# A two-stage network block on eight cores: token products over 128 partitions, idle products between the steps, and a new order of steps

## The diff under test

Operands of the token products (qkv, query, fc1, proj) get 128 partitions of which the upper 32 are zeros (cleared by GpSimd at the start, and by VectorE for those that share memory with the convolution's matrices), and the products contract all 128. The tiny product ahead of each "conv" step becomes one of the idle tile. RESTS puts 60 idle products of 512 columns into the opening, and each fwd, conv, back and pair step in slots 0 to 8 gets one such product in its own bank ahead of it (58 steps). The wait for the group averages has a semaphore of its own. PARTS and the order of steps within a slot change on all engines.

```diff
 
 
 
-KEEP_FIRST, KEEP_LAST = 16, 2
-KEEP = dict(mean=4, var=3)
-
-
-def kept(steps):
-
-    return [s for step in steps for s in ([("keep", KEEP[step[0]])] if step[0] in KEEP else []) + [step]]
-
-
-
-def opening():
+KEEP_FIRST = 16
+IDLE_WITH = dict(fwd=1, conv=1, back=1, pair=1)
+
+
+def opening_steps():
 
 
     fwd, setup, conv = forward(0), [("setup", p) for p in range(5)], conv_parts(0)
...
+RESTS = {0: 3, 1: 4, 2: 1, 3: 4, 4: 2, 6: 6, 13: 2, 15: 1, 16: 8, 19: 6, 23: 2, 31: 3, 32: 6, 34: 1, 38: 1, 44: 2, 49: 1, 51: 3, 54: 1, 56: 1, 57: 1, 62: 1}
+
+
+def opening():
+
+    return joined([[("keep", RESTS[i]), step] if i in RESTS else [step] for i, step in enumerate(opening_steps())])
 
 
 FILL_GAPS = tuple(range(12))
 PARTS = [
-    (forward(1)[9:], 10, 0.6),
-    (stats("in", 1), 2, 0.4),
+    (forward(1)[9:], 0, 0.2),
+    (stats("in", 1), 0, 1.4),
     (gn_steps("in", 1), 9, 3.2),
-    ([("pet", 1)], 21, 0.4),
-    (conv_parts(1), 24, 0.4),
-    (quads(["back"], 1), 29, 2.8),
-    (stats("mid", 1), 38, 3),
-    (gn_steps("mid", 1), 61, 3.8),
-    (stats("in", 2), 6, 3.6),
-    (stats("in", 3), 44, 1.6),
-    (gn_steps("in", 2), 54, 2.8),
-    (gn_steps("in", 3), 57, 3.6),
-    ([("pet", 2)], 69, 4.2),
-    (forward(2), 46, 0.8),
-    (conv_parts(2), 75, 2),
-    (pairs(2), 103, 0.2),
-    (stats("mid", 2), 115, 2.4),
-    (stats("mid", 3), 154, 10.2),
-    (gn_steps("mid", 2), 145, 1.4),
-    (gn_steps("mid", 3), 225, 3.2),
+    ([("pet", 1)], 19, 1.4),
+    (conv_parts(1), 23, 0.2),
+    (quads(["back"], 1), 29, 2),
+    (stats("mid", 1), 34, 4.6),
+    (gn_steps("mid", 1), 61, 4.6),
+    (stats("in", 2), 5, 2.8),
+    (stats("in", 3), 43, 1.4),
+    (gn_steps("in", 2), 37, 3.2),
+    (gn_steps("in", 3), 54, 4),
+    ([("pet", 2)], 74, 4.6),
+    (forward(2), 48, 1.8),
+    (conv_parts(2), 77, 2),
+    (pairs(2), 101, 0.2),
+    (stats("mid", 2), 114, 3.8),
+    (stats("mid", 3), 154, 11.6),
+    (gn_steps("mid", 2), 139, 4.2),
+    (gn_steps("mid", 3), 225, 3.4),
 ]
 PLACED = sorted(((int(first + every * i), step) for steps, first, every in PARTS for i, step in enumerate(steps)),
                 key=lambda x: x[0])
@@ -253,17 +253,30 @@
             rows, ring, cols = late_parts[name]
             return late[0:rows, late_end[name] - ring * cols:late_end[name]].rearrange("p (r f) -> p r f", r=ring)
 
-        xn, hid, o_sq, oT, w_qa, v_q = [late_part(name) for name in ("xn", "hid", "o_sq", "oT", "w_qa", "v_q")]
+        padded = {}
+
+        def sb_padded(name, shape, dt=F32):
+
+            padded[name] = sb(name, [128, *shape], dt)
+            return padded[name][0:C]
+
+        def late_padded(name):
+
+            padded[name] = late_part(name)
+            return padded[name][0:C]
+
+        hid, o_sq, v_q = [late_part(name) for name in ("hid", "o_sq", "v_q")]
+        xn, oT, w_qa = [late_padded(name) for name in ("xn", "oT", "w_qa")]
         circ_start = late_end["xn"] - TILE
         circ = late[0:CTOK, circ_start:circ_start + C * S].rearrange("p (c h) -> p c h", c=C)
         pe_c = sb("pe_c", [C, S])
         pe_s = sb("pe_s", [C, B, SECOND])
         u_s = sb("u_s", [CTOK, 2, CONV_CH])
-        w_qkv_hi, w_qkv_lo = sb("w_qkv_hi", [C, 3 * C], F32R), sb("w_qkv_lo", [C, 3 * C], F32R)
-        w_1_hi, w_1_lo = sb("w_1_hi", [C, HIDDEN], F32R), sb("w_1_lo", [C, HIDDEN], F32R)
+        w_qkv_hi, w_qkv_lo = sb_padded("w_qkv_hi", [3 * C], F32R), sb_padded("w_qkv_lo", [3 * C], F32R)
+        w_1_hi, w_1_lo = sb_padded("w_1_hi", [HIDDEN], F32R), sb_padded("w_1_lo", [HIDDEN], F32R)
         w_qT = sb("w_qT", [C, C])
         w_2p_hi, w_2p_lo = sb("w_2p_hi", [128, HM, C], F32R), sb("w_2p_lo", [128, HM, C], F32R)
-        w_p = sb("w_p", [C, C])
+        w_p = sb_padded("w_p", [C])
         vecs = sb("vecs", [C, 5])
         b_1 = sb("b_1", [128, HM])
         b_2 = sb("b_2", [C, 1])
@@ -285,7 +298,7 @@
         w_1 = xs[:, 0, 0:HIDDEN]
         w_qkv = xs[:, 1, 0:3 * C]
         xn_t = sb("xn_t", [TOK, CH * C])
-        xn_hi, xn_lo = sb("xn_hi", [C, SPLIT_RING, TILE], F32R), sb("xn_lo", [C, SPLIT_RING, TILE], F32R)
+        xn_hi, xn_lo = sb_padded("xn_hi", [SPLIT_RING, TILE], F32R), sb_padded("xn_lo", [SPLIT_RING, TILE], F32R)
         k_hat = sb("k_hat", [TOK, CH * C])
         a_acc = sb("a_acc", [C, C])
         a_bd = sb("a_bd", [C, C])
@@ -328,9 +341,9 @@
 
             return [p_root[0:TOK, 3 * KH * i + used.start:3 * KH * i + used.stop] for i in range(3)]
 
-        s_ident, s_vecs, s_const, s_circ = sem("s_ident"), sem("s_vecs"), sem("s_const"), [sem(f"s_circ{r}") for r in range(CIRC_PIECES + 1)]
+        s_ident, s_ones, s_vecs, s_const, s_circ = sem("s_ident"), sem("s_ones"), sem("s_vecs"), sem("s_const"), [sem(f"s_circ{r}") for r in range(CIRC_PIECES + 1)]
         s_setup_pe, s_setup_dve, s_setup_act, s_setup_pool = [sem(f"s_setup_{e}") for e in ("pe", "dve", "act", "pool")]
-        s_memset = sem("s_memset")
+        s_memset, s_pad = sem("s_memset"), sem("s_pad")
         s_load = [[sem(f"s_load{i}_{p}") for p in range(len(PIECES))] for i in range(B)]
         s_store = sem("s_store")
         s_gn_st, s_gn_mv, s_gn_mean, s_gn_far, s_gn_e, s_gn_var, s_gn_ve, s_gn_a, s_gn = [
@@ -624,13 +637,15 @@
 
                 if last_in_bank[step] is not None:
                     pe.wait_ge(*emptied(last_in_bank[step]))
+                if step[0] in IDLE_WITH and not is_early(step) and in_first_slots(step):
+                    keep_clock(bank_of[step], IDLE_WITH[step[0]])
                 return bank_of[step]
 
             def gn_mean(norm, i):
@@ -670,7 +685,7 @@
                         pe.wait_ge(s_circ[-1], 32)
                 if g == 0 and CONV_CH * p % CIRC_CH == 0:
                     pe.wait_ge(s_circ[CONV_CH * p // CIRC_CH], 32)
-                pe.matmul(dst[0:C, 0:1], ident[0:C, 0:C], ident[0:C, 0:1], start=True, stop=True)
+                pe.matmul(dst[:, 0:1], idle[:, 0:128], idle[:, 0:1], start=True, stop=True)
                 for k in range(CONV_CH):
                     for h, r in enumerate(COLUMNS):
                         c = CONV_CH * p + k + (HALF * h if g in ALONE else 0)
@@ -707,7 +722,7 @@
             def to_tokens(n):
                 if due(n):
                     if n == 0:
-                        for done_by, steps in SETUP_DONE:
+                        for done_by, steps in [*SETUP_DONE, (s_pad, len(padded) - 2)]:
                             pe.wait_ge(done_by, steps)
                     pe.wait_ge(s_xs, n + 1)
                     wait(pe, s_norm, n)
@@ -739,8 +754,8 @@
                         pe.wait_ge(s_xn_lo, n + 1)
                     wait(pe, s_kv, CH * n + k - 1)
                     t, r = slice(TOK * k, TOK * k + TOK), n % SPLIT_RING
-                    split_product(p_qkv[k % 2][0:TOK, 0:3 * C], xn_hi[:, r, t], xn_lo[:, r, t],
-                                  w_qkv_hi[:], w_qkv_lo[:]).then_inc(s_qkv, 1)
+                    split_product(p_qkv[k % 2][0:TOK, 0:3 * C], padded["xn_hi"][:, r, t], padded["xn_lo"][:, r, t],
+                                  padded["w_qkv_hi"][:], padded["w_qkv_lo"][:]).then_inc(s_qkv, 1)
@@ -762,11 +777,13 @@
 
             def query(n):
                 if due(n):
+                    if n == 0:
+                        pe.wait_ge(s_pad, len(padded))
                     pe.wait_ge(s_wqa, image(n) + 1)
                     dst = bank_for(("query", n))
                     for k in range(CH):
-                        mm = pe.matmul(dst[0:TOK, C * k:C * k + C], xn[:, n % XN_RING, TOK * k:TOK * k + TOK],
-                                       w_qa[:, image(n) % 2, :], start=True, stop=True)
+                        mm = pe.matmul(dst[0:TOK, C * k:C * k + C], padded["xn"][:, n % XN_RING, TOK * k:TOK * k + TOK],
+                                       padded["w_qa"][:, image(n) % 2, :], start=True, stop=True)
                     mm.then_inc(s_qa, 1)
 
             def fc1(n, m):
@@ -777,8 +794,8 @@
                         pe.wait_ge(s_wqa, B)
                     wait(pe, s_silu, HM * n + m - (n >= TAIL))
                     h, r = slice(128 * m, 128 * m + 128), n % SPLIT_RING
-                    split_product(hid_bank(n, m)[:, 0:TILE], w_1_hi[:, h], w_1_lo[:, h],
-                                  xn_hi[:, r], xn_lo[:, r]).then_inc(s_fc1, 1)
+                    split_product(hid_bank(n, m)[:, 0:TILE], padded["w_1_hi"][:, h], padded["w_1_lo"][:, h],
+                                  padded["xn_hi"][:, r], padded["xn_lo"][:, r]).then_inc(s_fc1, 1)
 
             def out_to_channels(n):
                 pe.wait_ge(s_ohat, n + 1)
@@ -805,7 +822,7 @@
             def proj(n):
                 if due(n):
                     pe.wait_ge(s_oT_sb, n + 1)
-                    pe.matmul(out_bank(n)[0:C, 0:TILE], w_p[:], oT[:, n % OT_RING], start=False, stop=True).then_inc(s_proj, 1)
+                    pe.matmul(out_bank(n)[0:C, 0:TILE], padded["w_p"][:], padded["oT"][:, n % OT_RING], start=False, stop=True).then_inc(s_proj, 1)
```

(84 more changed lines are left out.)

## The computation

```python
# x: (32, 96, 56, 56) float32
x = x + _L0_conv_ref(_gn(x), weight, bias, meta_pe)
x = x + _L1_conv_ref(_gn(x), qkv_w, proj_w, proj_b, ln_g, ln_b, fc1_w, fc1_b, fc2_w, fc2_b)

# _gn: group norm over 32 groups of 3 channels
# _L0_conv_ref: add meta_pe, repeat the rows (circular), depthwise conv with a 56x1 kernel, add bias
def _L1_conv_ref(x, qkv_w, proj_w, proj_b, ln_g, ln_b, fc1_w, fc1_b, fc2_w, fc2_b):
    C, NH, HD, EPS = 96, 8, 12, 1e-05
    B, Cc, H, W = x.shape
    L = H * W
    xs = jnp.transpose(x, (0, 2, 3, 1)).reshape(B, L, Cc)
    mu = jnp.mean(xs, axis=-1, keepdims=True)
    var = jnp.mean((xs - mu) ** 2, axis=-1, keepdims=True)
    xn = (xs - mu) / jnp.sqrt(var + EPS) * ln_g + ln_b
    mid = jax.nn.silu(xn @ fc1_w + fc1_b) @ fc2_w + fc2_b
    mid = mid.reshape(B, L, NH, HD).transpose(0, 2, 1, 3)
    qkv = (xs @ qkv_w).reshape(B, L, 3, NH, HD).transpose(2, 0, 3, 1, 4)
    q, k, v = (qkv[0], qkv[1], qkv[2])
    q = q / jnp.linalg.norm(q, axis=-1, keepdims=True)
    k = k / jnp.linalg.norm(k, axis=-1, keepdims=True)
    attn = jnp.einsum('bhld,bhle->bhde', k, v)
    o = 0.5 * v + 1.0 / math.pi * jnp.einsum('bhld,bhde->bhle', q, attn)
    o = o / jnp.linalg.norm(o, axis=-1, keepdims=True)
    o = o + mid
    o = o.transpose(0, 2, 1, 3).reshape(B, L, Cc)
    o = o @ proj_w + proj_b
    return jnp.transpose(o, (0, 2, 1)).reshape(B, Cc, H, W)
```

## Baseline

| | us |
|---|---|
| median of 3 runs | 442.13 (434.23 to 456.36) |
| the profiled execution | 433.92 |
| its span, slowest core (6) | 432.1 |
| TensorE busy | 398.0 (92%), weight loads 336.2 |
| VectorE / ScalarE / GpSimd busy | 302.9 / 244.9 / 221.8 |
| mean granted TensorE clock, core 6 | 0.803 |

### Profiler output for the unedited kernel

One profiled execution on the slowest core, in us unless ns is written; L12 is line 12 of the kernel. 1 busy time (PEld: TensorE's weight loads), 2 busy tenths in 40 slices (PEclk: granted clock), 3 DMA queues, 4 the chain that ended last, 5 costly groups with the idle time before them and its releaser, 6 DMA issues.

```text
span 432.1 us, 8752 instructions; the slowest of 8 cores (424.8 to 432.1 us)
## 1 busy us (share of the span) xinstructions
PE 398.0 (92%) x2911; PEld 336.2 (78%) x2911; DVE 302.9 (70%) x1013; ACT 244.9 (57%) x627; POOL 221.8 (51%) x313
## 2 busy tenths in 40 slices
PE   7898958999979999799989999999999999788996
PEld 3786847988969999587868887878888887567774
DVE  7456467688693537977876788887777776676663
ACT  2401554134743213347757888778888787556783
POOL 0000123043364214176976989888988988534252
PEclk9555555555665556959979999999999999999999
DMA  7993000000000000000000003000003000004011
GB/s 186 240 214 94 0 1 2 2 2 0 2 1 2 2 3 0 0 2 0 2 1 2 1 2 112 2 2 2 2 2 112 2 0 2 0 2 127 17 33 49
DMA packets 4736, 13.24 MB, mean 31 GB/s; under 512 B 1444, under 2 KB 2916, under 8 KB 4292
## 3 DMA queue, kind: packets, MB, share of 16 engines
q1 hardware_dynamic: 4692, 12.69, 11.5%
HBM read 7.87 MB, written 4.82 MB: 29 GB/s over the span
## 4 chain that ended last, share of the span: by engine, by line
PE 62%; DVE 10%; ACT 9%; POOL 9%; issue 8%; DMA 1%; SPq 0%; POOLq 0%; ACTq 0%; DVEq 0%
PE p_qkv L732 4%; PE p_conv L768 3%; PE p_qkv L733 3%; PE p_qkv L734 3%; PE p_conv L677 3%; PE p_tok L752 3%; PE p_hid L677 3%; PE p_out L808 3%; PE p_tok L718 2%; PE p_out L677 2%; PE p_ch L727 2%; DVE x L988 2%; POOL hid_lo L483 2%; PE p_out L732 2%; PE p_out L733 2%
## 5 line engine op out<-in xcount | busy, mean ns | idle before, releaser
L483 POOL TENSOR_TENSOR hid_lo<-late,hid_hi 128x448 fp32r<-128x448 f32 x47 | 54.3, 1156 | 39.6 <-ACT hid_hi L1250 39.4
L1243 ACT ACTIVATE late<-p_hid,b 128x448 f32<-128x448 f32 x73 | 46.8, 642 | 46.8 <-PE p_hid L734 46.0
L1343 POOL TENSOR_TENSOR ln_r<-ln_ve,pool_k 112x4 f32<-112x4 f32 x28 | 28.3, 1009 | 59.0 <-DVE ln_ve L1016 58.9
L1236 ACT ACTIVATE first<-p_qkv 112x192 f32<-112x192 f32 x112 | 37.4, 334 | 24.2 <-PE p_qkv L734 17.2
L1250 ACT CAST hid_hi<-late 128x448 fp32r<-128x448 f32 x84 | 48.2, 573 | 2.4 <-PE p_out L734 1.0
L1352 POOL TENSOR_TENSOR xn_lo<-late,xn_hi 96x448 fp32r<-96x448 f32 x28 | 31.9, 1138 | 32.8 <-ACT xn_hi L1220 31.7
L732 PE MATMUL p_qkv<-w_qkv_lo,xn_hi 96*112 96x288 f32 x112 | 44.2, 395 | 4.6 <-ACT first L1237 3.4
L1095 DVE TENSOR_TENSOR late<-p_conv,late 112x384 f32<-112x384 f32 x28 | 15.6, 558 | 35.2 <-PE p_conv L768 35.2
L733 PE MATMUL p_qkv<-w_qkv_hi,xn_hi 96*112 96x288 f32 x112 | 38.1, 340 | 0.0
L734 PE MATMUL p_qkv<-w_qkv_hi,xn_lo 96*112 96x288 f32 x112 | 38.0, 339 | 0.0
L1237 ACT COPY first<-p_qkv 112x192 f32<-112x192 f32 x112 | 35.9, 321 | 0.0
(11 more groups left out here) (218 smaller groups left out, 1088.2 us busy)
## 6 DMA issues: line engine op xcount, KB each, us to landing
x<-in_x SPq DMA_DIRECT2D x12, 336.0 KB, 14.3
out<-x SPq DMA_DIRECT2D x3, 1176.0 KB, 5.6
late<-in_circ SPq DMA_DIRECT2D x4, 294.0 KB
late<-in_circ SPq DMA_DIRECT2D x2, 588.0 KB
out<-x SPq DMA_DIRECT2D x7, 168.0 KB, 2.0
x<-in_x SPq DMA_DIRECT2D x4, 168.0 KB, 15.4
first<-in_fc_w SPq DMA_DIRECT2D x2, 144.0 KB, 8.0
const<-in_consts SPq DMA_DIRECT2D x1, 108.0 KB, 6.7
```

The costliest lines, as they stand in the source:

```text
L483: ops.tensor_tensor(hid_lo[:, m], hid[:, m], hid_hi[:, m].bitcast(F32), ALU.subtract).then_inc(s_hid_lo[m], 1)
L1236: nc.scalar.activation(sqr[:, k, :], src[0:TOK, 0:2 * C], ACT.Square, scale=ROOT_SCALE)
L1243: nc.scalar.activation(hid[:, m], hid_bank(n, m)[:, 0:TILE], ACT.Silu, bias=b_1[:, m:m + 1]).then_inc(s_silu, 1)
```

## A guess before measuring

It took the kernel as bound by TensorE, at half clock where the change acts. Savings of 13, 3, 10 and 3 us make 29, discounted to 19 for the clock: 434 minus 19 is about 415 us, range 398 to 435.

## Timing with the edit

Change in run time: -8.5%.

The changed kernel takes 397.94 us (median of 4, 397.09 to 398.67), the kernel before 438.84 us in the same comparison (434.23 to 456.36): ratio 0.915, 95% interval 0.911 to 0.919, a gain of 37 us. Ratios and intervals in this document leave out slow executions, over 1.5% above the fastest of the same kernel or with one die longer at a lower clock, which here are 442.13 and 456.36 us of the kernel before. The profiled execution took 397.09 us, its slowest core 395.3.

What follows compares the result with a forecast made beforehand.

Steps and rivals of the forecast that it cites:

- the stretch from 11 to 88 us: Opening and first slots: TensorE busy 66 us, but loads run until about 36 us and VectorE has 47; 10 us saved.
- the slots at the full clock: From slot 10 on, 242 to 421 us: TensorE works 95% of the time, the change only reorders steps; nothing counted.
- the late convolution: 132 to 168 us, TensorE full at half clock: 36 us becomes 18 plus twelve idle products and waits; about 13 saved.
- The fillers (the idle products): 60 in the opening, 58 in the first slots: 0.39 us each, half at full clock; should help hold 2.4 GHz.
- 88 to 116 us gives 3: Stretch from 88 to 116 us: VectorE is busy 23.2 of 28 us, which leaves 3 us to save.
- The falls of the clock at 124 and 184 us: At 124 and 184 us the clock falls; the change may give 3 us there.
- The clock would hold in two thirds of the stretch: Where the change acts, 56-row products remain the bulk of the convolution, so the saving of 29 us becomes 19.
- GpSimd's clears delay the first shift: At the start GpSimd clears some 14,500 columns, 14 us, so the first shift may come 1 or 2 us later.
- The way to the other side: Clock stays at 1.2 GHz, 118 idle products cost 46 less 11 us: about 465, or 445; slower by over 2% 0.12.

## Looking back

### Why the prediction had the direction and only part of the cause

The forecast was 415 us (398 to 435), faster with a chance of 0.74. The kernel took 397.94 us, ratio 0.915, at the very edge of the range. It won 37 us by the ratio, 41 by the medians, where 19 were forecast. It is in part luck that the time still lies at the edge: the forecast had 10 us for the stretch from 11 to 88 us, which gave 4, and nothing for the slots at the full clock, where the order of the last slots alone gave 5.5.

**The main cause of the 37 us is that TensorE runs the late convolution (37.8 us before, 23.3 after), and then the slots around it, at 2.4 instead of 1.2 GHz; and one line that the forecast did not speak of is enough by itself to lift the late convolution, and gives 16.5 us**: the one-column product ahead of each of the 24 convolution steps, formerly float32 over a 96x96 matrix, now a bf16 product of the idle tile. With this line alone changed in the kernel before, the time fell from 435.27 to 418.79 us (ratio 0.962, 0.957 to 0.968). With it put back in the new order, without zero rows and without added idle products, the time rose from 407.9 to 423.0. The line's own time is the smaller part: these products cost TensorE 10.1 us before and 4.6 with the line changed. The remaining 11 us come from the clock, which was 0.50 throughout the late convolution on every core before, and with the line changed rose inside it on every core, on the slowest within the fourth of its twelve steps. What about the small product does it, its shorter stay (0.14 against 0.30 to 0.41 us), its one bf16 instruction in place of two float32 ones, or its full 128 partitions, was not separated.

That the line is enough does not show that the changed kernel needs it. There all eight cores are at full clock from 102 us on, ahead of the late convolution at 118 to 120, and where the old product stood in the new order, the two cores of the trace that entered at full clock kept it. The changed kernel with the old small product alone put back was not run, nor the kernel before with zero rows and idle products and the old small product.

Added in this sequence, the new order then takes the time from 418.8 to 407.9, zero rows and idle products from 407.9 to 397.9. In another sequence the shares differ: with the small product, zero rows and idle products but the old order the kernel took 413.4, so the order is then worth 15.5.

Point by point:

- *TensorE bounds the stages that run at half clock, so the late convolution would fall from 36 us to 18 plus fillers, 13 saved.* Right in size: 37.8 us became 23.3, granted clock 0.50 to 1.00. The cause given was incomplete: it was put down to zero rows and to the idle products at the bank turns. Without those 58 products the kernel takes 398.0 us, the same; and without the zero rows and all the fillers the late convolution still rises to full clock in its middle. Both runs have the new small product; whether zero rows and fillers would do it beside the old one is open.
- *The fillers (the idle products) cost 0.39 us each at half clock or half of that, and keep the clock up.* The 0.39 is a mean over 16 products in which the clock rose, at 6.5 us, so the price at half clock is above it; at the full clock one was followed by the next product after 0.22 us. They come out even in the slots (398.0 against 397.9 us). In the opening they pay: without those 60 the kernel took 404.5 us. But not where the forecast had its 10 us: slot 0 begins at 54.7 us, at 55.8 before, though the granted clock of the opening rose from 0.50 to 0.87, and the whole stretch from 11 us to just behind the convolution of image 1 fell from 79 to 75. They pay in slots 2 to 4, where without them five of eight cores take 33.6 to 34.7 us at 0.70 and with them all take 29.7 at 0.94; by what path is open.
- *88 to 116 us gives 3.* Too low. From just behind the convolution of image 1 to the late convolution, 40.2 us became 33.9. In slots 2 to 4, which overlap this stretch, the zero rows make 4.6 us on the slowest core, and with 96 partitions put back the whole kernel took 402.7 us: with 96 partitions the granted clock there was 0.65 on five of eight cores, with 128 it was 0.94 on all.
- *The falls of the clock at 124 and 184 us give 3.* Behind the late convolution nothing came: from its end to slot 12, 42.1 us became 41.8.
- *Nothing for the slots at full clock, since there the change only reorders.* This term was put at nothing, and it failed. The order of the last slots alone is worth 5.5 us: with the old one put back the kernel takes 403.4 us, and TensorE again waits 2.1 us for the attention output's copy ahead of the projection and 1.0 us for the normalised keys. Slots 10 to 14 gave another 6.5 us on the slowest core (53.2 to 46.7) and 1.4 to 3.0 on the others. In them, before, TensorE of the slowest core stood 1.60 us behind a norm step that held up VectorE, and ran at 1.2 GHz for nearly 7 us from then on:

```profile
219.07 0.99 PE L808 MATMUL p_out<-late,w_p 96*96 96x448 f32 x2
221.66 0.86 PE L718 MATMUL p_tok<-const,xs 96*112 96x96 f32 x4 [1.60 <-DVE a_acc L1085]
...
226.39 0.57 PE L733 MATMUL p_out<-hid_hi,w_2p_hi 128*96 128x448 f32 x1
...
228.71 0.36 PE L732 MATMUL p_hid<-xn_lo,w_hi 96*128 96x448 f32 x1
```

- *The clock would hold in two thirds of the stretch, so 29 becomes 19.* The mean granted clock went from 0.80 to 0.96. The discount was made for a doubt about the 56-row products of the convolution, and the same 56-row products run at 1.00 behind the idle small product, and behind the old one too on the two cores that entered at full clock.
- *GpSimd's clears delay the first shift by 1 or 2 us.* Right, and free: they ended at 13.1 us, its first real step moved from 13.2 to 15.0, and slot 0 still came earlier.
- *The way to the other side, 445 to 465 us with the clock left at 1.2 GHz.* Nothing of it came. Its own terms (434 and 46 less 11) make 469, not 465.

The Trainium skill, "TensorE: Matmul & The Clock Gate", Part 1, says that the half-rate clock is the default and that sustained activity releases it. By that rule alone the clock should not have stayed at half rate in two stretches of before in which TensorE is recorded busy the whole time, 88 to 116 us (28.00 of 28.00, clock 0.51) and 132 to 168 us (36.00 of 36.00, clock 0.50). It rose only at the very end of the first and not at all in the second, and the measurement decides. The same page, Part 2, "Step-by-step: what each phase is for", says that loading a matrix takes a time that doesn't depend on its row count. The trace agrees: the loads of qkv's 112 columns took 177 ns in the mean over 96 rows and 176 ns over 128, and the products follow each other every 0.13 us at the full clock in both.

### What to carry to other kernels

Where TensorE shows full busy and a granted clock of 0.50, look first for what runs badly between the products, down to helpers of one column: a float32 product with a matrix load of its own ahead of 32 small ones cost 16.5 us in the kernel before. Of the 118 fillers, taking 60 out of the changed kernel cost 6.5 us and taking the other 58 out cost nothing. Put such lines under test one by one, and look at every core, since the slowest decides and cores with the same program can differ in the clock; a change that comes as fillers, padding and a new order can win most by its smallest line. Count the reordering of a stage that is already at the full clock too: its waits (5.5 us in the last slots) show in the list of waits before the change.

### What the runs showed of the hardware

- A stage can be stable at either clock. With the new order and the old small product, 14 of the 48 cores of six executions took 403.6 to 405.6 us and 34 took 417.6 to 421.7, with the same instructions. Of the two cores compared in the trace, the one at 404.4 us ran the late convolution at 2.4 GHz, its clock having risen between 120 and 126 us, just ahead of the stage; the one at 420.1 us ran it at 1.2 GHz to its end. With the idle small product in the old product's place, no core of a trace stayed at 1.2 GHz to the end of it.
- TensorE busy for the whole of 36 us did not raise its clock from 1.2 GHz (before, 132 to 168 us: 36.00 of 36.00 us, clock 0.50).
- 32 more partitions of zeros in the same products raised the mean granted clock of slots 2 to 4 from 0.65 to 0.94 on five of eight cores and took 4.6 us off them on the slowest, at the same pace per product at the full clock (0.13 us). Three cores had about this clock (0.83 to 0.94) without them.
- GpSimd's clear of 32x4480 float32 took 3.83 us, 0.86 ns a column; VectorE's of 32x512 took 0.48 us, 0.94 ns a column.
